# Weight casts in 48 pieces, and three smaller reorderings, in an eight-core FFN–attention–FFN kernel

## The chip, the cores and the metric

One Trainium2 chip; the kernel runs as the same program on 8 cores, each core with its own sequence of 2048 tokens and with all of the weights. The metric is device time of the slowest core, in microseconds (us); the time of a kernel is the median of its runs.

## The reference, cut to what matters

```python
# x: (8, 2048, 1024) f32, one row of 8 for each core
x = x + 0.5 * ffn(layernorm(x), w_gate, w_up, w_down)      # int32 weights, dequantized by 1/127
x = x + attn(layernorm(x), Wq, Wk, Wv, Wo, omega, W1, b1, W2, b2, gamma, beta)
x = x + 0.5 * ffn(layernorm(x), w_gate, w_up, w_down)      # the same int32 weights again
# ffn:  h = silu(x @ w_gate.T) * (x @ w_up.T);  h @ w_down.T      (hidden 3072)
# attn: causal linear attention, 16 heads of 64, features phi of width 128:
#   phi(u) = exp(u @ omega.T - max) / sqrt(128) + 1e-6
#   out_t = sum_{s<=t} (phi(q_t).phi(k_s)) v_s / (sum_{s<=t} phi(q_t).phi(k_s) + 1e-6)
#   y = batch + out @ Wo;  i = gamma * norm(y) + beta;  attn = relu(i @ W1 + b1) @ W2 + b2
```

## The kernel before, in words

A core's 2048 tokens stand in SBUF as 16 tiles `x_tm` of 128 tokens by 1024, and are worked on in 4 blocks of 512 tokens (b = 0 to 3). All weights pass through a ring of 8 slots in SBUF (`ring`, 2048 bf16 columns by 128 partitions, 512 KB each). One slot feeds 16 matmuls of 128x128 by 512 columns (32 in the first pass, where two blocks share a slot). `slot_list` is the order of all slots.

The weights arrive in HBM as int32 or float32. A change of type in a transfer is made only by DMAs that POOL issues. For the gate, up and down weights, POOL loads each slot with a cast (`pool_program`, L706, L709, L720), PE uses it, and SP also stores it as bf16 (L657, into `gu_b` and `d_b`), to be loaded again later without a cast. For the attention's weights POOL issues whole casts from HBM to HBM, `q_b<-q_f`, `k_b`, `v_b`, `o_b` (L722 to L725, four slots each), then `w1_b` and `w2_b` (L730 and L732, sixteen slots each). From slot 36 on SP fills the ring with plain loads (L688), each as soon as the slot eight places ahead of it was used up by PE. Before the first q, k, v, o, w1 and w2 slot it waits for the semaphore of the cast (L673 to L684).

Order on PE (`pe_program`): wait for all five constants (L854), transposes of block 0; first pass: gate and up for blocks 0 and 1 in turns (`pair`, L765; 48 times 16 matmuls), down for both (L885); then gate/up and down for block 2 (`gu`, `down`), q, k, v of block 0; then gate/up and down of block 3 with the attention of block 0 spread between the matmul groups as 75 steps over 80 ticks; and so on, each further stage with an attention spread in it, to the last two FFN blocks, which run alone.

`down` and `w2` run as `row_groups` (L800): four PSUM banks, one for each 128 tokens, and one slot at a time for all four. Before, `down` waits for all 24 hidden tiles of the block (`s_h`, L828) and `w2` for all 32 (`s_relu`, L848) before the first matmul. A hidden tile is made by ACT (tanh, L953) and DVE (L1075, L1080).

The attention's steps (`pe_attn`, L567, and the like for ACT, DVE and POOL) use four more PSUM banks `a_ps`: P (projections), T (transposed features, `pe_ftr` L438, read by `act_fme` L461), M1 (scores `pe_scores` L485, masked by `dve_mask` L496, also block transposes) and M2 (outputs). Every fourth item the finished 128x512 output is transposed into M1 (`pe_otr`, L547) and read by `act_oev` (L556). Since M1 is also the scores' bank, PE first waits for the last mask (L592), and the scores after it wait for `act_oev` (L575).

Start of the program: SP's queue has x tiles 0 and 2, the identity, x 4 and 6, then mask, b1, gamma/beta and b2 (L643 to L651); ACT's has x 1, 3, 5, 7; POOL issues slots 0 to 7 and omega, and then makes the reciprocal standard deviations (`pool_rstd`, L268) that DVE's normalization (L294) waits for.

Of the kernel before, what the change touches and what calls it, by code (L numbers as in the profile page):

```python
# [27 lines left out]
RING = 8  # L28
# [12 lines left out]
def build():  # L41
# [29 lines left out]
    with es:  # L71
# [27 lines left out]
        phalf = sbuf("phalf", 1, F32)  # L99
        bst = sbuf("bst", 24, F32)  # L100
# [17 lines left out]
        s_const = sem("s_const")  # L118
        s_om = sem("s_om")
# [427 lines left out]
        def pe_otr(e, g):  # L547
            o = (g % 2) * 512
            e.wait_ge(s_scl, 4 * g + 4)
            for j in range(4):  # L550
                r = e.transpose(M1_BF[:, j * 128:(j + 1) * 128],  # L551
                                aotm[:, o + j * 128:o + (j + 1) * 128], ident[:, :])
            r.then_inc(s_otr, 1)

        def act_oev(e, g):
            b, c, k0 = g // 8, (g // 2) % 4, 4 * (g % 2)  # L556
            e.wait_ge(s_otr, g + 1)
            if g % 8 == 0:
                e.wait_ge(*((s_up, 72), (s_wo, 16), (s_v, 48), (s_v, 64))[b])
            e.copy(o_buf[b][:, :].rearrange("p (k t) -> p k t", k=8)  # L560
                   [:, k0:k0 + 4, c * 128:(c + 1) * 128],
                   M1_BF[:, 0:512].rearrange("p (k t) -> p k t", k=4)).then_inc(s_oev, 1)
# [4 lines left out]
        def pe_attn(e, b, s):  # L567
            i, t0 = s // 2, 32 * b
            if s % 2 == 0:
                if i < 32:  # L570
                    pe_proj(e, t0 + i)
                if 0 <= i - 3 < 32:

                    if i >= 9 and (i - 1) % 4 == 0:
                        e.wait_ge(s_oev, 8 * b + (i - 1) // 4 - 1)  # L575
# [3 lines left out]
            else:  # L579
                if 0 <= i - 1 < 32:  # L580
                    pe_ftr(e, t0 + i - 1)
# [60 lines left out]
        def sp_program(e):  # L642
# [3 lines left out]
            for t in (4, 6):  # L646
                e.dma_start(xt(t), xin[t * 128:(t + 1) * 128, :]).then_inc(s_x[t], 16)
# [18 lines left out]
            for n in range(SL_GU2, len(slots)):  # L666
# [6 lines left out]
                if n == SL_GU2 + 24 + 12:  # L673
                    e.wait_ge(s_cq, 16)
                if n == SL_GU2 + 24 + 12 + 4:
                    e.wait_ge(s_ck, 16)
                if n == SL_GU2 + 24 + 12 + 8:
                    e.wait_ge(s_cv, 16)
                if n == SL_GU2 + 24 + 12 + 12 + 36 + 4:
                    e.wait_ge(s_co, 16)  # L680
                if n == SL_GU2 + 24 + 12 + 12 + 36 + 16:
                    e.wait_ge(s_cw1, 16)
                if n == SL_GU2 + 24 + 12 + 12 + 36 + 16 + 16:
                    e.wait_ge(s_cw2, 16)  # L684
# [15 lines left out]
            e.wait_ge(s_const, 16 * 5)  # L700
            e.wait_ge(s_out, 16 * 20)

        def pool_program(e):
# [18 lines left out]
            e.dma_start(q_b, q_f, max_dma_last_dim=8192).then_inc(s_cq, 16)  # L722
            e.dma_start(k_b, k_f, max_dma_last_dim=8192).then_inc(s_ck, 16)
            e.dma_start(v_b, v_f, max_dma_last_dim=8192).then_inc(s_cv, 16)
            e.dma_start(o_b, o_f, max_dma_last_dim=8192).then_inc(s_co, 16)  # L725
            for j in range(4):
                pool_ln_rstd(e, LN2, 0, j)
            for j in range(4):
                pool_ln_rstd(e, LN1, 3, j)
            e.dma_start(w1_b, w1_f, max_dma_last_dim=8192).then_inc(s_cw1, 16)  # L730
            e.wait_ge(s_up, 72)
            e.dma_start(w2_b, w2_f, max_dma_last_dim=8192).then_inc(s_cw2, 16)  # L732
            for b in range(NB):
                pool_attn(e, b)
                if b in (1, 2):
# [5 lines left out]
                e.wait_ge(s_const, 80)  # L741
# [8 lines left out]
        def pe_program(e):  # L750
# [49 lines left out]
            def row_groups(lhs, n_slots, done, evicted, n0, side):  # L800
# [25 lines left out]
            def down(n_h, n0, side):  # L826

                e.wait_ge(s_h, n_h)  # L828
                row_groups(big, 6, s_d, s_dx, n0, side)
# [17 lines left out]
            def w2(b, side):  # L847
                e.wait_ge(s_relu, 32 * (b + 1))  # L848
                row_groups(big, 8, s_w2, s_w2x, 8 * b, side)
# [4 lines left out]
            e.wait_ge(s_const, 80)  # L854
# [88 lines left out]
        def act_program(e):  # L943
# [47 lines left out]
            for t in (1, 3, 5, 7):  # L991
                e.dma_start(xt(t), xin[t * 128:(t + 1) * 128, :]).then_inc(s_x[t], 16)
            e.wait_ge(s_const, 80)
# [331 lines left out]
```

## Time and profile before

| what | value |
|---|---|
| median of 3 runs | 1969.36 us (1969.16 to 1970.22) |
| the profiled execution, as timed | 1970.61 us |
| its span, slowest core (core 6) | 1969.0 us; the eight cores 1959.7 to 1969.0 |
| PE busy | 1817.1 us, 92% |
| DVE, ACT, POOL busy | 777.7, 533.1, 164.3 us |
| HBM read and written, one core | 311.12 MB and 52.43 MB |

The page gives busy time of each engine, then the span in 40 slices of 49.2 us with the busy tenths, the granted PE clock and the load of the 16 DMA engines. PE is the engine that everything runs for; where it isn't busy, the list of waits says what ended its idle time. The rows on which the prediction rests are in the section after the next.

### The profile page before, as it was taken

The page shows a single profiled execution, that of the slowest core. Times are in us where ns is not written, and L with a number is a line of the kernel's source. Part 1 is how long each engine was busy: PE and PEld are TensorE (multiplying, and loading weights), DVE is VectorE, ACT ScalarE, POOL GpSimd, SP SyncE. Part 2 cuts the span into 40 slices and gives each one's busy share as a digit, 9 for nine tenths or more (in the row PEclk, how much of TensorE's full clock was granted, in tenths as well). Part 3 has the DMA queues.
Part 4 walks back from the last instruction along what each step waited for, and adds up shares of the span by engine and source line. Part 5 has one row for each costly group of instructions (what it writes and reads, how often), then busy time and mean ns, then how long its engine had stood idle before and what let it go on. Part 6 is the DMA issues. An engine that isn't in the chain of part 4 may idle for free.

```text
span 1969.0 us, 31216 instructions; the slowest of 8 cores (1959.7 to 1969.0 us)
## 1 busy us (share of the span) xinstructions
PE 1817.1 (92%) x9903; PEld 884.2 (45%) x10096; DVE 777.7 (40%) x1697; ACT 533.1 (27%) x1137; POOL 164.3 (8%) x312
## 2 busy tenths in 40 slices
PE   0999998976679899999999999999999999999999
PEld 0444444432235454555444445445555444444444
DVE  2453215510037654455556342356642320242241
ACT  0221001200115432654323253134435122020110
POOL 1110000000000002011300000030000200000000
PEclk9999999998889999999999999999999999999999
DMA  9667999899993334333444344444335444444543
GB/s 220 189 150 146 193 144 164 209 162 160 163 209 130 107 123 148 129 117 114 135 150 133 117 171 138 141 139 138 128 132 174 149 150 146 154 147 146 193 157 107
DMA packets 81563, 296.32 MB, mean 150 GB/s; under 512 B 8960, under 2 KB 9088, under 8 KB 81408
## 3 DMA queue, kind: packets, MB, share of 16 engines
q1 hardware_dynamic: 69264, 248.11, 39.0%
q0 software_dynamic: 11568, 44.11, 16.3%
q10 hardware_dynamic: 576, 2.10, 0.4%
q8 instruction: 90, 1.47, 0.3%
q14 instruction: 65, 0.53, 0.1%
HBM read 311.12 MB, written 52.43 MB: 185 GB/s over the span
## 4 chain that ended last, share of the span: by engine, by line
PE 84%; DMA 11%; issue 2%; DVE 1%; ACT 1%; SPq 0%; another core or an unknown queue 0%; DVEq 0%; ACTq 0%; POOL 0%; POOLq 0%
PE d_ps L774 31%; PE d_ps L811 27%; PE d_ps L791 15%; DMA ring<-gu_b 4%; DMA ring<-k_b 2%; DMA ring<-d_b 2%; PE a_ps L885 2%; PE d_ps L885 2%; DMA b2r_s<-b2r 2%; PE a_ps L444 1%; PE a_ps L302 1%; PE a_ps L491 1%; PE a_ps L410 1%; PE a_ps L409 1%; PE a_ps L551 0%
## 5 line engine op out<-in xcount | busy, mean ns | idle before, releaser
L811 PE MATMUL d_ps<-ring,big 128*128 128x512 bf16 x2118 | 491.9, 384 | 35.7 <-DMA ring<-d_b 20.1
L811 PEld LDWEIGHTS d_ps<-ring,big 128*128 128x128 bf16 x2176 | 209.0, 99 | 275.3 <-issue 51.8
L953 ACT ACTIVATE th_t<-d_ps 128x512 f32<-128x512 f32 x192 | 115.2, 600 | 629.7 <-PE d_ps L774 626.8
L774 PE MATMUL d_ps<-fmX,ring 128*128 128x512 bf16 x1122 | 263.8, 383 | 11.9 <-DMA ring<-gu_b 7.7
L774 PE MATMUL d_ps<-fmZ,ring 128*128 128x512 bf16 x1124 | 257.8, 382 | 10.3 <-DMA ring<-gu_b 8.7
L1075 DVE SCALAR_TENSOR_TENSOR th_t<-th_t,d_ps 128x512 f32<-128x512 f32 x192 | 131.7, 686 | 252.0 <-ACT th_t L953 251.8
L427 ACT ACTIVATE ftm<-a_ps,nmax 128x128 bf16<-128x128 f32 x512 | 146.5, 369 | 234.6 <-DVE nmax L417 230.5
L774 PEld LDWEIGHTS d_ps<-fmZ,ring 128*128 128x128 bf16 x1152 | 111.1, 98 | 138.0 <-issue 15.2
L774 PE MATMUL d_ps<-fmY,ring 128*128 128x512 bf16 x753 | 168.1, 379 | 2.1 <-ACT fmY L311 1.4
L774 PEld LDWEIGHTS d_ps<-fmX,ring 128*128 128x128 bf16 x1152 | 110.0, 99 | 133.7 <-issue 16.7
L791 PE MATMUL d_ps<-fmY,ring 128*128 128x512 bf16 x622 | 149.8, 392 | 20.4 <-DMA ring<-k_b 10.3
L791 PE MATMUL d_ps<-fmX,ring 128*128 128x512 bf16 x623 | 142.4, 379 | 0.9
L1080 DVE SCALAR_TENSOR_TENSOR big<-d_ps,th_t 128x512 bf16<-128x512 f32 x168 | 116.2, 692 | 50.3 <-PE d_ps L774 44.7
L985 ACT ACTIVATE big<-d_ps,b1c_s 128x512 bf16<-128x512 f32 x128 | 88.6, 692 | 136.1 <-PE d_ps L791 135.6
L417 DVE TENSOR_REDUCE nmax<-a_ps 128x4 f32<-128x512 f32 x128 | 88.0, 688 | 94.2 <-PE a_ps L410 93.6
L774 PEld LDWEIGHTS d_ps<-fmY,ring 128*128 128x128 bf16 x768 | 75.0, 98 | 91.4 <-issue 1.5
L483 POOL CAST sb<-Sf 128x130 bf16<-128x130 f32 x120 | 39.6, 330 | 867.7 <-PE a_ps L522 655.7
L791 PEld LDWEIGHTS d_ps<-fmY,ring 128*128 128x128 bf16 x640 | 61.8, 100 | 93.0 <-issue 31.9
L976 ACT ACTIVATE qkv<-d_ps 128x512 bf16<-128x512 f32 x64 | 38.3, 598 | 208.3 <-PE d_ps L791 208.3
L1107 DVE SCALAR_TENSOR_TENSOR x_tm<-d_ps,x_tm 128x512 f32<-128x512 f32 x48 | 32.8, 690 | 151.4 <-PE d_ps L811 150.9
L791 PEld LDWEIGHTS d_ps<-fmX,ring 128*128 128x128 bf16 x640 | 60.8, 98 | 66.9
L466 ACT COPY ffm<-a_ps 128x512 bf16<-128x512 bf16 x128 | 76.0, 594 | 44.5 <-PE a_ps L522 42.8
(88 smaller groups left out, 1538.5 us busy)
## 6 DMA issues: line engine op xcount, KB each, us to landing
ring<-gu_b SPq DMA_DIRECT2D x144, 512.0 KB, 3.8
ring<-w_b SPq DMA_DIRECT2D x128, 512.0 KB, 3.6
ring<-d_b SPq DMA_DIRECT2D x72, 512.0 KB, 3.5
w_b<-w_f POOLq DMA_DIRECT2D x2, 8192.0 KB, 138.2
ring<-gu_i POOLq DMA_DIRECT2D x24, 512.0 KB, 7.5
gu_b<-ring SPq DMA_DIRECT2D x24, 512.0 KB, 7.3
ring<-q_b SPq DMA_DIRECT2D x16, 512.0 KB, 3.5
ring<-k_b SPq DMA_DIRECT2D x16, 512.0 KB, 4.0
```

What stands on the lines that cost most here:

```text
L417: e.tensor_reduce(nmax[:, (t % 2) * 4:(t % 2) * 4 + 4], P_PS[:, :].rearrange("p (a b) -> p a b", a=4), axis=AX.X, op=ALU.max, negate=True) ...
L427: r = e.activation(ftm[:, o + j * 128:o + (j + 1) * 128], P_PS[:, j * 128:(j + 1) * 128], AF.Exp, bias=nmax[:, (t % 2) * 4 + j:(t % 2) * 4 ...
L466: e.copy(ffm[:, o:o + 512], T_BF[:, 0:512]).then_inc(s_fme, 1)
L483: e.tensor_copy(state_of(sb, t), state_of(Sf, t)).then_inc(s_sb, 1)
L774: r = e.matmul(d_ps[bank][:, :], ring[:, so + g * 1024 + k * 128:so + g * 1024 + (k + 1) * 128], xT[:, k * 512:(k + 1) * 512], start=(k == ...
L791: r = e.matmul(d_ps[bank][:, :], ring[:, so + j * 1024 + k * 128: so + j * 1024 + (k + 1) * 128], xT[:, k * 512:(k + 1) * 512], start=(k = ...
L811: r = e.matmul(d_ps[t][:, :], lhs[:, o:o + 128], ring[:, so + i * 512:so + (i + 1) * 512], start=(s == 0 and i == 0), stop=(s == n_slots - ...
L885: r = e.matmul(acc[:, :], (big, qkv)[t // 4][:, o:o + 128], ring[:, so + i * 512:so + (i + 1) * 512], start=(s == 0 and i == 0), stop=(s = ...
L953: e.activation(th_t[:, (n % 2) * 512:(n % 2 + 1) * 512], d_ps[2 * (n % 2)][:, :], AF.Tanh, scale=TANH_SC).then_inc(s_tanh, 1)
L985: e.activation(big[:, f * 512:(f + 1) * 512], d_ps[f % 4][:, :], AF.Relu, bias=b1c[:, f:f + 1]).then_inc(s_relu, 1)
L1075: e.scalar_tensor_tensor(th_t[:, o:o + 512], th_t[:, o:o + 512], 1.0, d_ps[2 * (n % 2)][:, :], ALU.add, ALU.mult).then_inc(s_gm, 1)
L1080: e.scalar_tensor_tensor(dst, d_ps[2 * (n % 2) + 1][:, :], H_SC, th_t[:, o:o + 512], ALU.mult, ALU.mult).then_inc(s_h, 1)
```

## The change

What it does: (1) the casts of the attention's weights become 48 DMAs of one slot each, issued by POOL one at a time: 11 among the loads of the first pass, 8 at every third pair of block 2's gate/up, 5 in its down, 4 in q and k of block 0, 19 in the steps of the attention of block 0 and one after it; SP waits for 16 per piece. (2) At the start SP sends x 0 and 2 and the four small constants first; x 4 to 7 follow once x 2 has landed; b2 is sent at slot 12 under a semaphore of its own; x 8 to 15 go out later. POOL sends slot 0, then slot 1 once x 2 has landed and slots 2 to 7 and omega once x 3 has. PE and ACT wait for four constants instead of five, and ACT runs one tanh on a single column while it waits. (3) `down` and `w2` wait for their input four tiles at a time, slot by slot, in the first half. (4) The attention's output transposes go to the second half of bank T, before the feature transposes of the step; PE waits there for `act_fme` instead of the mask, and the next feature transposes wait for `act_oev`.

```diff
@@ pe_ftr
+            i = t % 32 + 1
+            if i % 4 != 0 and i >= 9:
+                e.wait_ge(s_oev, 8 * (t // 32) + i // 4 - 1)
@@ pe_otr
             e.wait_ge(s_scl, 4 * g + 4)
+            e.wait_ge(s_fme, 32 * (g // 8) + min(4 * (g % 8) + 7, 32))
             for j in range(4):
-                r = e.transpose(M1_BF[:, j * 128:(j + 1) * 128],
+                r = e.transpose(T_BF[:, 512 + j * 128:512 + (j + 1) * 128],
@@ pe_attn, even step
-                    if i >= 9 and (i - 1) % 4 == 0:
-                        e.wait_ge(s_oev, 8 * b + (i - 1) // 4 - 1)
@@ pe_attn, odd step
+                if i >= 8 and i % 4 == 0:
+                    pe_otr(e, 8 * b + i // 4 - 2)
                 if 0 <= i - 1 < 32:
                     pe_ftr(e, t0 + i - 1)
...
-                if i >= 8 and i % 4 == 0:
-                    e.wait_ge(s_am, t0 + min(i - 2, 32))
-                    pe_otr(e, 8 * b + i // 4 - 2)
@@ pool_attn
+                if b == 0 and s % 4 == 1:
+                    cast_piece(e)
@@ sp_program
             e.dma_start(ident[:, :], idb_in).then_inc(s_const, 16)
-            for t in (4, 6):
-                e.dma_start(xt(t), xin[t * 128:(t + 1) * 128, :]).then_inc(s_x[t], 16)
             e.dma_start(maskji[:, :], msk_in).then_inc(s_const, 16)
             e.dma_start(b1c[:, :], b1c_in).then_inc(s_const, 16)
             e.dma_start(gbc[:, :], gbc_in).then_inc(s_const, 16)
-            e.dma_start(b2r[:, :], b2r_in).then_inc(s_const, 16)
+            e.wait_ge(s_x[2], 16)
+            for t in range(4, 8):
+                e.dma_start(xt(t), xin[t * 128:(t + 1) * 128, :]).then_inc(s_x[t], 16)
             for n in range(SL_GU2):
-                if n in (2, 4):
-                    for t in range(4 * (n // 2) + 4, 4 * (n // 2) + 8):
+                if n in (5, 7):
+                    for t in range(4 * (n // 2), 4 * (n // 2) + 4):
                         e.dma_start(xt(t), xin[t * 128:(t + 1) * 128, :]).then_inc(s_x[t], 16)
+                if n == 12:
+                    e.dma_start(b2r[:, :], b2r_in).then_inc(s_b2r, 16)
...
-                    e.wait_ge(s_cq, 16)
+                    e.wait_ge(s_cq, 64)
@@ new
+        def cast_piece(e):
+            if n_cast[0] < len(pieces):
+                dst, src, i, done = pieces[n_cast[0]]
+                n_cast[0] += 1
+                e.dma_start(dst[i], src[i], max_dma_last_dim=8192).then_inc(done, 16)
@@ pool_program
-            for n in range(2):
+            e.dma_start(slot(0), slots[0][0], max_dma_last_dim=8192).then_inc(s_lc[0], 16)
+            e.wait_ge(s_x[2], 16)
+            e.dma_start(slot(1), slots[1][0], max_dma_last_dim=8192).then_inc(s_lc[1], 16)
+            e.wait_ge(s_x[3], 16)
+            for n in range(2, RING):
                 e.dma_start(slot(n), slots[n][0], max_dma_last_dim=8192).then_inc(s_lc[n], 16)
             e.dma_start(omT[:, :], omD_in).then_inc(s_om, 16)
-            for n in range(2, RING):
-                e.dma_start(slot(n), slots[n][0], max_dma_last_dim=8192).then_inc(s_lc[n], 16)
...
+                if n % 5 in (0, 2):
+                    cast_piece(e)
+            for i in range(N_GU):
+                if i % 2 == 0 and i < 8:
+                    pool_ln_rstd(e, LN2, 0, i // 2)
+                if i in (9, 11, 13, 15):
+                    pool_ln_rstd(e, LN1, 3, (i - 9) // 2)
+                if i % 3 == 0:
+                    e.wait_ge(s_up, 48 + i)
+                    cast_piece(e)
+            for i in range(5):
+                e.wait_ge(s_d, 96 + 8 * i + 4)
+                cast_piece(e)
+            for i in range(4):
+                e.wait_ge(s_qk, 4 * i + 1)
+                cast_piece(e)
             for b in range(NB):
                 pool_attn(e, b)
+                if b == 0:
+                    cast_piece(e)
@@ row_groups, hf == 0, at each slot
+                        if made and hf == 0:
+                            e.wait_ge(made, n_made + 4 * (s + 1))
@@ pe_program, first pass, down
-            e.wait_ge(s_h, 48)
...
+                    if hf == 0:
+                        e.wait_ge(s_h, first_pass.index((1, 4 * s + 3)) + 1)
@@ act_program
-            for t in (1, 3, 5, 7):
+            for t in (1, 3):
                 e.dma_start(xt(t), xin[t * 128:(t + 1) * 128, :]).then_inc(s_x[t], 16)
-            e.wait_ge(s_const, 80)
+            e.wait_ge(s_half, 1)
+            e.activation(warm[:, :], phalf[:, :], AF.Tanh).then_inc(s_warm, 1)
+            e.wait_ge(s_const, 64)
```

## Rows read from the trace of the kernel before

**Rows 1.** The page: busy tenths and granted PE clock in 40 slices of 49.2 us.

```profile
PE   0999998976679899999999999999999999999999
PEclk9999999998889999999999999999999999999999
```

**Rows 2.** PE's waits, whole span: line, what ended it, total us, times, longest.

```profile
PE a_ps L302 <- DMA b2r_s<-b2r: 44.4, 1, 44.4
...
PE d_ps L811 <- DVE big L1080: 9.9, 6, 3.5
...
PE a_ps L551 <- DVE amT L501: 6.3, 6, 1.8
...
PE d_ps L811 <- ACT big L985: 2.1, 2, 1.3
PE d_ps L885 <- DVE qkv L1080: 1.5, 1, 1.5
```

**Rows 3.** The chain that ended last, 0 to 60 us: start us, us, what.

```profile
6.59 37.54 DMA b2r_s<-b2r
```

**Rows 4.** Timeline, 0 to 60: start us, us, engine line op out<-in xcount [idle before <-releaser].

```profile
3.44 3.21 POOL L709 DMA_DIRECT2D ring<-gu_i  x6
...
9.69 0.57 POOL L273 TENSOR_TENSOR rstd<-veps,phalf 128x1 f32<-128x1 f32 x1
...
15.46 0.79 DVE L294 TENSOR_SCALAR lntm<-x_tm,mv,rstd 128x1024 bf16<-128x1024 f32 x1
...
16.17 0.69 DVE L263 BATCH_NORM_STATS2 bst<-x_tm 128x6 f32<-128x512 f32 x1
...
45.47 1.28 ACT L311 ACT_TABLE_LOAD   x1 [45.47 <-PE a_ps L302]
...
50.67 8.34 PE L774 MATMUL d_ps<-fmX,ring 128*128 128x512 bf16 x31 [2.35 <-ACT fmX L311]
```

**Rows 5.** DMA issues of the page: KB each, us from issue to landing.

```profile
o_b<-o_f POOLq DMA_DIRECT2D x1, 2048.0 KB, 102.1
...
gbc_s<-gbc SPq DMA_DIRECT2D x1, 8.0 KB, 32.6
```

**Rows 6.** PE's timeline, 300 to 600: the stages around the casts.

```profile
300.38 3.62 PE L885 MATMUL d_ps<-ring,big 128*128 128x512 bf16 x16
...
307.29 7.07 PE L774 MATMUL d_ps<-fmZ,ring 128*128 128x512 bf16 x31
314.20 0.61 PE L302 MATMUL a_ps<-ident,lntm 128*128 128x128 bf16 x8
...
407.90 13.97 PE L811 MATMUL d_ps<-ring,big 128*128 128x512 bf16 x63 [1.16 <-DVE big L1080]
...
561.74 5.30 PE L774 MATMUL d_ps<-fmX,ring 128*128 128x512 bf16 x16 [3.54 <-DMA ring<-gu_b]
...
578.89 1.91 PE L774 MATMUL d_ps<-fmX,ring 128*128 128x512 bf16 x8
```

**Rows 7.** DMA queues, 390 to 550 us: packets, MB, share of 16 engines.

```profile
q0 software_dynamic: 3333, 13.59, 64.9%
q1 hardware_dynamic: 3331, 12.14, 33.0%
```

**Rows 8.** DMA rate, 580 to 620 us, one value for each us (no cast under way).

```profile
GB/s 311 295 352 291 332 242 385 414 401 430 381 344 115 12 266 246 0 0 205 320 0 0 156 369 8 0 205 320 16 0 119 381 25 0 74 356 94 0 20 295
```

**Rows 9.** A window, 90 to 160 us: busy us (instructions) by engine, PEclk, DMA share, GB/s.

```profile
90.00:160.00 70.00, 69.63 (x343) 32.69 (x349) 35.39 (x55) 16.00 (x24) 9.66 (x18) 1.00 0.66 143
```

**Rows 10.** POOL's timeline: issues of a cast, and a state copy in the attention.

```profile
255.20 0.62 POOL L725 DMA_DIRECT2D o_b<-o_f  x1
...
595.44 0.30 POOL L483 CAST sb<-Sf 128x130 bf16<-128x130 f32 x1 [3.82 <-PE a_ps L517]
```

**Rows 11.** PE's timeline and the window around the start of `down` of block 0, third stage.

```profile
1085.14 1.86 PE L811 MATMUL d_ps<-ring,big 128*128 128x512 bf16 x4 [3.53 <-DVE big L1080]
...
1050.00:1100.00 50.00, 46.04 (x268) 22.86 (x271) 26.17 (x65) 15.10 (x41) 2.33 (x8) 0.93 0.36 116
```

More of the change, by code:

```diff
@@ L99, in build @@
         phalf = sbuf("phalf", 1, F32)
+        warm = sbuf("warm", 1, F32)
         bst = sbuf("bst", 24, F32)
@@ L118, in build @@
         s_const = sem("s_const")
+        s_b2r = sem("s_b2r")
+        s_warm = sem("s_warm")
         s_om = sem("s_om")
@@ L561, in act_oev @@
                    [:, k0:k0 + 4, c * 128:(c + 1) * 128],
-                   M1_BF[:, 0:512].rearrange("p (k t) -> p k t", k=4)).then_inc(s_oev, 1)
+                   T_BF[:, 512:1024].rearrange("p (k t) -> p k t", k=4)).then_inc(s_oev, 1)
         def pe_attn(e, b, s):
@@ L673, in sp_program @@
                 if n == SL_GU2 + 24 + 12:
-                    e.wait_ge(s_cq, 16)
+                    e.wait_ge(s_cq, 64)
                 if n == SL_GU2 + 24 + 12 + 4:
-                    e.wait_ge(s_ck, 16)
+                    e.wait_ge(s_ck, 64)
                 if n == SL_GU2 + 24 + 12 + 8:
-                    e.wait_ge(s_cv, 16)
+                    e.wait_ge(s_cv, 64)
                 if n == SL_GU2 + 24 + 12 + 12 + 36 + 4:
-                    e.wait_ge(s_co, 16)
+                    e.wait_ge(s_co, 64)
                 if n == SL_GU2 + 24 + 12 + 12 + 36 + 16:
-                    e.wait_ge(s_cw1, 16)
+                    e.wait_ge(s_cw1, 256)
                 if n == SL_GU2 + 24 + 12 + 12 + 36 + 16 + 16:
-                    e.wait_ge(s_cw2, 16)
+                    e.wait_ge(s_cw2, 256)
                 if n == SL_GU2:
@@ L699, in sp_program @@
                                 xt(t)[:, hf * 512:(hf + 1) * 512]).then_inc(s_out, 16)
-            e.wait_ge(s_const, 16 * 5)
+            e.wait_ge(s_const, 64)
             e.wait_ge(s_out, 16 * 20)
+        pieces = ([(q_b, q_f, i, s_cq) for i in range(N_QK)]
+                  + [(k_b, k_f, i, s_ck) for i in range(N_QK)]
+                  + [(v_b, v_f, i, s_cv) for i in range(N_V)]
+                  + [(o_b, o_f, i, s_co) for i in range(N_O)]
+                  + [(w1_b, w1_f, i, s_cw1) for i in range(N_W1)]
+                  + [(w2_b, w2_f, i, s_cw2) for i in range(N_W2)])
+        n_cast = [0]
+        def cast_piece(e):
[3 more added lines that the diff above has]
+                e.dma_start(dst[i], src[i], max_dma_last_dim=8192).then_inc(done, 16)
         def pool_program(e):
             e.memset(phalf[:, :], -0.5).then_inc(s_half, 1)
-            for n in range(2):
+            e.dma_start(slot(0), slots[0][0], max_dma_last_dim=8192).then_inc(s_lc[0], 16)
[3 more added lines that the diff above has]
+            for n in range(2, RING):
                 e.dma_start(slot(n), slots[n][0], max_dma_last_dim=8192).then_inc(s_lc[n], 16)
             e.dma_start(omT[:, :], omD_in).then_inc(s_om, 16)
-            for n in range(2, RING):
-                e.dma_start(slot(n), slots[n][0], max_dma_last_dim=8192).then_inc(s_lc[n], 16)
             e.wait_ge(s_half, 1)
@@ L721, in pool_program @@
                             max_dma_last_dim=8192).then_inc(s_lc[n % RING], 16)
[L722 to L732, printed above, removed]
+                if n % 5 in (0, 2):
[14 more added lines that the diff above has]
+                cast_piece(e)
             for b in range(NB):
                 pool_attn(e, b)
+                if b == 0:
+                    cast_piece(e)
                 if b in (1, 2):
@@ L739, in pool_program @@
                     pool_rstd(e, sti_no(b) + j, 1e6)
-                e.wait_ge(s_const, 80)
+                e.wait_ge(s_b2r, 16)
                 e.wait_ge(s_y, 8 * (b + 1))
@@ L798, in column_groups, with row_groups @@
                         side()
-            def row_groups(lhs, n_slots, done, evicted, n0, side):
+            def row_groups(lhs, n_slots, done, evicted, n0, side, made=None, n_made=0):
                 for hf in range(2):
@@ L826, in down @@
             def down(n_h, n0, side):
-                e.wait_ge(s_h, n_h)
-                row_groups(big, 6, s_d, s_dx, n0, side)
+                row_groups(big, 6, s_d, s_dx, n0, side, s_h, n_h - 24)
             def q_part(b, xT, side):
@@ L847, in w2 @@
             def w2(b, side):
-                e.wait_ge(s_relu, 32 * (b + 1))
-                row_groups(big, 8, s_w2, s_w2x, 8 * b, side)
+                row_groups(big, 8, s_w2, s_w2x, 8 * b, side, s_relu, 32 * b)
             def attn(b, ticks):
                 return spread(lambda bb, s: pe_attn(e, bb, s), b, ticks)
-            e.wait_ge(s_const, 80)
+            e.wait_ge(s_const, 64)
             for j in range(4):
```

2 lines of the change are left out of this document (1 added, 1 removed).

## The prediction

> **What bounds the kernel now.** I read the page's slices first, then PE's waits, then PE's timeline where the slices are thin. PE is busy in 9 tenths nearly everywhere and its clock is granted in full, but for the first slice and slices 7 and 9 to 12, which cover some 300 to 600 us [rows 1]. The waits name the causes: 44.4 us before the first instruction, for the b2 row; 9.9 us at the start of `down` for DVE's last hidden tile; 6.3 us before the output transposes for the mask; 2.1 us before `w2` for ACT [rows 2]; between them PE stalls for ring slots, as the one of 3.54 us at 561.74 [rows 6]. So PE sets the time, and each microsecond of PE idle time saved is one of the span, unless the next thing is late.
>
> Undisturbed, 16 matmuls (one slot) take 3.45 us (two of them from 300.38 to 307.29), and one block transpose between them adds 0.45 [rows 6]. With that each stage has an ideal. All sums are for core 6, the slowest.
>
> **Start.** PE's first instruction waits for the constants' queue alone: b2 was issued at 6.59 us and landed 37.54 later [rows 3]. It leaves the condition. Gamma/beta, the last constant that stays in it, landed 32.6 us after its issue [rows 5], with x 4 to 6 and x 5, 7 and the first cast loads ahead of it or beside it. In the changed order only x 0 and 2 stand ahead, and from the landing of x 2 (about 13.9) on, slots 1 to 7 beside it. I put the constants at 20 to 24 us.
>
> But POOL is moved too. It waits for x 3, which is in by 16.2 at the latest (its statistics start then), and then issues six slots, 3.2 us, and omega, about 0.5 [rows 4]. Only after that, at 20.0, does it make block 0's reciprocal deviations, which it made from 9.3 on before. Chain: 0.8 to the first (add and power, 0.57 for the latter), DVE's normalization 0.8 (21.6), then for tiles 2 and 3 statistics (two of 0.69, overlapping, plus aggregation: 1.6) and normalization in turns: 23.2, 24.0, 25.6, 26.4, POOL again, 27.2 [rows 4]. PE's last transposes 0.9, ACT's copy 1.0: first matmul at 29.3, against 50.67 [rows 4]. The table load of 1.28 us on ACT [rows 4] is gone behind the wait, but no longer on this chain. Gain 21.4; I take 21.5. Ends: constants at 30 (each of the four behind one slot's cast) leave 15; x 3 in at 14 gives 24.
>
> x 4 to 7 and slots 2 to 7 then alternate. Before, eight slots and as many tiles were done about when b2 landed, at 44.1 [rows 3], from about 8 on: 4.5 us for one of each. So x 4 is in at about 26 and x 7 at 40, each wanted some 3 us later. Cover is thin; I charge 1 us, up to 4.
>
> **First pass with 11 casts.** Its DMA share is 0.66 [rows 9], with 0.4 casts to come per 6.9 us slot, each about 4 us of all 16 engines (0.649 of 160 us for 13.59 MB, at 0.524 MB for a piece: 4.0 [rows 7]): 1.6 us, 0.23 of share. It fits at 0.89, and the loads are issued seven slots before use. Nothing is lost; at the worst 3 us, if a load waits behind two pieces. The slot-wise wait before its `down` (L885) gains the 1.5 us that stand there [rows 2].
>
> **The stages around the casts.** Block 2's gate/up took 407.90 − 307.29 = 100.6 us; ideal 24 x 3.45 + 8 x 0.45 = 86.5; 14.1 lost. Down, q, k and v are 24 slots, 82.9 us; they ended at 561.74 − 3.54 = 558.2, so took 150.3; 67.4 lost. The next gate/up lost 20.7 − 9.6 (2.5 slots and three attention steps) = 11.1 to 578.89 [rows 6]. Together 92.6 us, for slots that were late and for the half clock that follows (slices at 8 tenths [rows 1]).
>
> Why the slots were late: while a cast was under way both queues moved as many packets, 3333 and 3331 [rows 7]. The ring so got 12.14 MB in 160 us, a slot in 6.9 us where PE wants one in 3.45; a piece took 6.17. With no cast, the refill at 580 to 592 ran near 350 GB/s [rows 8], 1.5 us a slot. A piece is therefore harmless if the rest of its interval refills the ring.
> - Gate/up of block 2, a piece per 10.8 us: 6.17/6.9 + 4.6/1.5 = 4.0 slots against 3 used. Full ring.
> - Down, 6.9 us: 0.9 + 0.5 = 1.4 against 2. Five pieces: −3.1 slots.
> - q and k, same rhythm, the first three: −1.9.
> - At k's 13th group the fourth is issued, and the attention's steps 1, 5 and 9 have nothing to wait for on POOL: four pieces in a row, 24.7 us; ring 3.6 slots, PE 6.9: −3.3.
> - From step 13 on, four steps are 8.8 us (an item of two steps takes 4.13 [rows 10], 75 steps over 80 ticks): 0.9 + 1.8 = 2.7 against 2.1. It recovers.
>
> Sum −8.3 slots against 7 ahead: 1.3 slots short at 3.4 us each, 4.5 us, and one half-clock piece, 1.5: 6 us, around v of block 0. Ends: 0 (the ring refilled a little quicker) and 28 plus 6 for the clock, 34 (no slot ahead counts). I take 6, near the low end, since by the refill's row the ring is full when down begins [rows 8].
>
> The Trainium skill (DMA: Bandwidth & Descriptors, "Anatomy of one DMA") gives a software-issued DMA about 2.0 us fixed beside its bytes. For 42 more DMAs that would be an estimated 84 us of cast queue. The rows speak against it in a queue that is kept full: four casts of 2048 KB queued together ended 102.1 us after the last issue [rows 5], 6.4 us per 512 KB, much as the 6.17 within one of 8192 KB [rows 7], so size hardly enters. Since the engines stay free in such a gap, the sum would be no other.
>
> **Down and w2 by slots.** Of the 9.9 us [rows 2] the 1.16 before 407.90 [rows 6] is counted; 8.7 are left. A bank is free two or three groups later than now asked, 1.7 to 2.6 us of cover; only the longest, 3.53 [rows 11], keeps about 0.4: gain 8.3. The half clock beside it (0.93 of 50 us at full clock is 6.8 us at half, 3.4 us of work [rows 11]) goes too. `w2`: 2.1. The added waits, one per slot in the first half, are met long before: 0, at most 1.
>
> **Output transposes.** They leave the mask's wait, 6.3 us [rows 2]. New: `s_fme`, which the feature transposes of that step want anyway, and `s_scl`, which `pe_out` of that step wants too; queued behind them now are the feature transposes. If DVE's tail is late these start up to 0.9 us later, 32 times. I take 5, near the removed wait, since `pe_out` met the same semaphore a few transposes later; ends −3 and 7.
>
> **Sum.** 21.5 − 1 + 1.5 + 92.6 − 6 + (8.3 + 3.4 + 2.1 + 5 = 18.8) = 127.4 us. Span 1969.0 − 127.4 = 1841.6; the profiled execution was timed 1.6 above its span, but the median of runs, 1969.36, is only 0.4 above it. Forecast 1842.0.
>
> **Rivals.**
> (a) *The ring has no reserve*: it isn't full when down begins, since the last loads and stores of the first pass run beside casts. Then all 8.3 slots cost 3.4, 28, and the clock 6: 34 instead of 6, 1870. For it: with 11 casts added the first pass leaves a tenth of the engines free. Against: block 2's gate/up, 86 us with refill to spare, lies between.
> (b) *Pieces cost what they cost*: pacing gives no refill, as one piece waits until the last is done. The 92.6 us lay on 48 pieces; the 29 from down on (5, 4, 19, 1) at 32 pieces' 78.5, 2.45 each, 71 us instead of 6: 1907. Against: [rows 8].
> (c) *Slower*: POOL is held at each issue of a cast in the attention until the queue has room, and its state copies and deviations, which PE needs, come late. POOL has 8.8 us per piece, so it decides from 8.8 + 127/20 = 15.2 us an issue; at 16, 20 x 7.2 = 144 us are lost: 1986. Against: with three casts queued, an issue took 0.62 us [rows 10]. The skill (same page, "SWDGE vs HWDGE vs iDMA") says GpSimd's descriptor writes are locked out while VectorE is in a two-port mode, and the attention is where DVE has such short bf16 operations. No row here shows an issue beside them.
> (d) *The start isn't won as meant*: each small constant still waits behind one cast packet for each of its own, as gamma/beta's 32.6 us [rows 5] may come from; with POOL's chain behind that, half the gain, 1842 + 10 = 1852.
>
> **How the numbers follow.** Forecast 0.68; (a) 0.15; (b) 0.06; (c) 0.02; (d) 0.09. The likeliest case has 1832 to 1860 by the ends of its terms, not all at once. The range adds (d) and (a): 1830 to 1870. A measurement tells about 0.2%, 4 us, from no change: faster 0.97, same 0.01, slower 0.02.
>
> **What would show it.** PE's first matmul at 29 (POOL's first power at 20). Block 2's gate/up without a wait for a slot, 86.5 us. One or two slot waits around v of block 0 and none after. No wait for the mask before the output transposes. Clock in full beyond 50 us but for one or two short stretches. What would make it wrong: late slots through all of block 0's attention, or PE waiting for `act_oev` or DVE's tail at every fourth item.

## The result, and the profile after

| | before | changed |
|---|---|---|
| median | 1969.79 us (4 runs, 1969.16 to 1971.32) | 1839.42 us (4 runs, 1837.99 to 1840.47) |
| ratio | | 0.9337, 95% interval 0.932 to 0.9353 |
| span of the slowest core | 1969.0 us (core 6) | 1838.3 us (core 3) |
| spans of all cores | 1959.7 to 1969.0 | 1833.1 to 1838.3 |

The kernel became 130.4 us faster; forecast were 127.4 and a time of 1842.0. Executions in which the cores of one die show a lower clock in all of their work are left out of the comparisons below, which leaves two in x3 and in x11 and no ratio there, so that these two are compared by the span of the profiled execution. The chips differ by a few us (the kernel before took 1971 to 1978 on the later ones), so times from different chips are compared by their ratio to the kernel before on the same chip: a ratio of 0.001 is 2.0 us. "Tail" below is the time from the start of block 3's gate/up to the end.

The page of the changed kernel, slices of 46 us:

```profile
PE   4999999999999999999999999999999999999999
...
PEclk9999999999999999999999999999999999999999
DMA  9999986999876843334444544443354444444643
```

Slices 7 and 9 to 12 [rows 1] have no dent left, and the clock is granted in full. The first five rows of PE's waits answer to [rows 2]; five more of 1.2 us and less follow them, none of them for a DMA:

```profile
PE a_ps L305 <- DVE lntm L297: 24.3, 4, 21.0
PE d_ps L811 <- DMA ring<-gu_b: 2.8, 2, 2.4
PE a_ps L412 <- ACT ftm L430: 1.5, 4, 0.7
PE d_ps L811 <- ACT fmY L314: 1.4, 1, 1.4
PE d_ps L811 <- ACT fmX L314: 1.2, 1, 1.2
```

The wait for b2 is gone, and what ends the first wait is now DVE's normalization. The timeline of the start (start us, us, engine line op) answers to [rows 4] and shows who holds DVE up:

```profile
15.27 3.18 POOL L737 DMA_DIRECT2D ring<-gu_i  x6
18.38 0.60 POOL L738 DMA_DIRECT2D omT<-omD  x1
18.93 0.31 POOL L273 TENSOR_SCALAR veps<-mv 128x1 f32<-128x1 f32 x1
19.39 0.57 POOL L276 TENSOR_TENSOR rstd<-veps,phalf 128x1 f32<-128x1 f32 x1
...
20.07 0.81 DVE L297 TENSOR_SCALAR lntm<-x_tm,mv,rstd 128x1024 bf16<-128x1024 f32 x1 [9.09 <-POOL rstd L276]
...
29.57 8.59 PE L811 MATMUL d_ps<-fmX,ring 128*128 128x512 bf16 x32 [1.25 <-ACT fmX L314]
```

DVE had been idle for 9.09 us, waiting for a number that POOL could have made at about 10, when the first tile's statistics were there. The stages of [rows 6], on PE's timeline after:

```profile
285.00 7.07 PE L811 MATMUL d_ps<-fmZ,ring 128*128 128x512 bf16 x32
...
371.45 41.60 PE L851 MATMUL d_ps<-ring,big 128*128 128x512 bf16 x192
412.89 27.79 PE L828 MATMUL d_ps<-fmY,ring 128*128 128x512 bf16 x128
440.52 13.98 PE L851 MATMUL d_ps<-ring,fmY 128*128 128x512 bf16 x64
454.33 3.62 PE L811 MATMUL d_ps<-fmX,ring 128*128 128x512 bf16 x16
...
468.79 2.82 PE L811 MATMUL d_ps<-fmX,ring 128*128 128x512 bf16 x8 [2.42 <-DMA ring<-gu_b]
```

Gate/up of block 2 takes 86.45 us (100.6 before), down to v 82.88 (150.3 before), both without a wait. The only late slots come right after v, 2.8 us on this core; three of the other seven cores have 0.6 to 2.1 us, four have none. A stretch of half clock (1.2 instead of 2.4 GHz) from 469.6 to 473.0 us follows on core 3 and costs 1.7 us. Core 0 has neither: its tail is 1379.4 us, that of core 3 1384.0, and that of core 6 in the kernel before 1410.8 (from 558.2).

### The profile page after: what moved, and what is told of

Same layout as the page of the kernel before. It is cut to its first block, busy times and chain, and to the rows that moved or that the text cites. A ratio compares the mean times of both kernels' runs of the same rounds, so it can differ in the third digit from the quotient of the medians.

```text
span 1838.3 us, 31579 instructions; the slowest of 8 cores (1833.1 to 1838.3 us)
## 1 busy us (share of the span) xinstructions
PE 1798.1 (98%) x10096; PEld 879.3 (48%) x10096; DVE 777.5 (42%) x1697; ACT 533.1 (29%) x1138; POOL 186.3 (10%) x354
## 4 chain that ended last, share of the span: by engine, by line
PE 94%; DMA 2%; DVE 1%; issue 1%; ACT 1%; POOL 0%; DVEq 0%; ACTq 0%; POOLq 0%; SPq 0%
PE d_ps L811 35%; PE d_ps L851 31%; PE d_ps L828 18%; PE a_ps L923 2%; PE d_ps L923 2%; DMA ring<-gu_b 2%; PE a_ps L451 1%; PE a_ps L305 1%; PE a_ps L498 1%; PE a_ps L412 1%; DMA x_tm<-xin 1%; PE a_ps L413 1%; PE a_ps L463 0%; PE a_ps L524 0%; ACT ftm L430 0%
## 5 line engine op out<-in xcount | busy, mean ns | idle before, releaser
L811 PE MATMUL d_ps<-fmX,ring 128*128 128x512 bf16 x1152 | 266.4, 382 | 4.2 <-DMA ring<-gu_b 2.8
L811 PE MATMUL d_ps<-fmY,ring 128*128 128x512 bf16 x768 | 169.2, 379 | 1.4 <-ACT fmY L314 1.4
L828 PE MATMUL d_ps<-fmX,ring 128*128 128x512 bf16 x640 | 144.9, 379 | 0.0
L828 PE MATMUL d_ps<-fmY,ring 128*128 128x512 bf16 x640 | 144.1, 379 | 0.0
```

The source lines that it names most:

```text
L811: r = e.matmul(d_ps[bank][:, :], ring[:, so + g * 1024 + k * 128:so + g * 1024 + (k + 1) * 128], xT[:, k * 512:(k + 1) * 512], start=(k == ...
L828: r = e.matmul(d_ps[bank][:, :], ring[:, so + j * 1024 + k * 128: so + j * 1024 + (k + 1) * 128], xT[:, k * 512:(k + 1) * 512], start=(k = ...
```

## The experiments

Each is an edit of the changed kernel; the code shown is cut to what matters. In all, PE's stage starts were read from the timeline as above. x1 to x4 take back one part each. By the spans of the slowest cores they lose 90.3, 19.1, 15.6 and 4.6 us, 129.6 together, where the whole change gained 130.7.

**x1, the casts as before.**

```diff
+            e.dma_start(q_b, q_f, max_dma_last_dim=8192).then_inc(s_cq, 16)   # k, v, o alike
...
+            e.dma_start(w1_b, w1_f, max_dma_last_dim=8192).then_inc(s_cw1, 16)
+            e.wait_ge(s_up, 72)
+            e.dma_start(w2_b, w2_f, max_dma_last_dim=8192).then_inc(s_cw2, 16)
-                cast_piece(e)      # at all of its places
```

> The changed kernel, but with the casts as before: four of 2 MB and two of 8 MB at the old places. Start, slot-wise waits and output transposes stay new. My theory (each microsecond of cast contention costs the ring half its slots, and only pacing gives them back): the 92.6 us come back, less the 4 that the changed kernel still loses, so 1839.4 + 88 = about 1927 us. Rival (the start and the waits carry more than I gave them, the casts less): 1890 us or lower.

Measured: 1930.78 us, ratio 0.9785 (0.9768 to 0.9803); against 0.9337 that is 88 us. PE's waits:

```profile
PE d_ps L801 <- DMA ring<-gu_b: 20.6, 9, 3.7
PE d_ps L841 <- DMA ring<-d_b: 19.4, 8, 3.5
PE d_ps L818 <- DMA ring<-k_b: 9.7, 4, 3.6
PE d_ps L818 <- DMA ring<-q_b: 9.6, 4, 3.4
PE d_ps L841 <- DMA ring<-v_b: 9.1, 4, 3.1
```

These are 68 us of waits for slots, and the half clock between them makes up the rest (a mean clock of 0.987 over 1928.6 us is about 50 us at the lower level, or 25 us of work). The theory holds, and the casts carry two thirds of the gain.

**x5, 48 pieces, but not paced.** The same places as in x1, with 16, 16 and 16 pieces:

```diff
+            for i in range(16):
+                cast_piece(e)
...
+            for i in range(16):
+                cast_piece(e)
+            e.wait_ge(s_up, 72)
+            for i in range(16):
+                cast_piece(e)
```

> The changed kernel with its 48 pieces, but issued where the large casts of before were: 16 after the last load of the first pass, 16 after the reciprocal deviations, 16 once block 2's gate/up is done. Theory (pacing does it, the size of a DMA nothing): as with the large casts, about 1927 us. Rival (smaller DMAs let the ring's loads in between): clearly under 1900. Second rival (a fixed cost of about 2 us for each software-issued DMA, which stretches the cast queue by up to 84 us): the stalls last longer, 1940 or more.

Measured: 1921.2 us, ratio 0.9746 (0.9729 to 0.9764). Without the pace 81 of the 88 us are lost again; the intervals of x5 and x1 do not overlap, so the smaller DMAs by themselves are worth something, about 8 us. x5 takes away two things at once, the gaps between pieces and the eleven pieces that the changed kernel has already issued in the first pass; what the earlier start is worth without the gaps was not tested. Of the three expectations the first is right but for the 8 us. The queues over 390 to 490 us, x5 first, then x1, beside [rows 7]:

```profile
q0 software_dynamic: 2267, 8.28, 64.9%
q1 hardware_dynamic: 2274, 8.27, 34.2%
```

```profile
q0 software_dynamic: 2103, 8.55, 67.0%
q1 hardware_dynamic: 2107, 7.70, 31.9%
```

In both a packet of one queue goes with one of the other. With pieces the ring gets a slot in 6.3 us instead of 6.8 (0.524 MB of 8.27 or 7.70 in 100 us), and the cast queue needs 6.3 us for 512 KB instead of 6.1 (of 8.28 or 8.55). The same views count the packets under 512 B, of which the loads of a slot have their share: 501 of 4545 in x5, 243 of 4214 in x1. So each piece seems to bring such packets of its own, each of which lets one of the ring's through; this fits both numbers, but no run isolates it. The Trainium skill (DMA: Bandwidth & Descriptors, "Anatomy of one DMA") gives each software-issued DMA about 2.0 us of fixed cost. Between x1 and x5 the time per 512 KB grew by 0.2 us only, and the kernel became faster: in a queue that is kept full hardly any of such a cost is seen.

**x11, the pace kept, but four slots to a cast.**

```diff
+        pieces += [(w1_b, w1_f, 4 * i, s_cw1) for i in range(4)]      # 12 in all
...
+            if n % 4 == 0 and n // 4 < len(pieces):
+                dst, src, i, done = pieces[n // 4]
+                e.dma_start(dst[i:i + 4], src[i:i + 4], max_dma_last_dim=8192).then_inc(done, 16)
```

> The changed kernel with 12 casts of four slots each (2 MB), issued at every fourth of its trigger points, so that the mean pace is the same. Theory (the ring's reserve of seven slots bridges 25 us of contention, so the pace counts and not the piece): in gate/up no wait; in down, q, k and v somewhat more than with single pieces, some 5 us: 1844 us. Rival (only short pieces with a gap behind each keep the ring full): 1860 or more.

Measured: 1866.25 and 1866.86 us, beside 1971 for the kernel before; the profiled span is 1865.2, 27 us more than the changed kernel's. The expected time was wrong and the rival's was met, but the loss is not where either placed it. Block 2's gate/up had no late slot, and after it slots were late by 6.7 us, near the 5 foreseen: the reserve of the ring works as summed. The loss is in the first pass. PE's and POOL's timeline:

```profile
110.81 5.01 PE L809 MATMUL d_ps<-fmX,ring 128*128 128x512 bf16 x16 [11.98 <-DMA ring<-gu_i]
...
189.44 4.95 PE L809 MATMUL d_ps<-fmX,ring 128*128 128x512 bf16 x15 [7.11 <-DMA ring<-gu_i]
```

```profile
71.26 0.53 POOL L747 DMA_DIRECT2D ring<-gu_i  x1 [6.73 <-PE d_ps L809]
71.78 0.65 POOL L725 DMA_DIRECT2D q_b<-q_f  x1
77.82 0.54 POOL L747 DMA_DIRECT2D ring<-gu_i  x1 [5.39 <-PE d_ps L809]
```

Here the loads that PE waits for (`gu_i`, with a cast) stand in POOL's own queue. The one issued at 77.82, just behind q's four slots, is the load for which PE waits until 110.81; q's cast, issued at 71.78, took 35.6 us to land. And the reserve of the first pass is smaller than that of the later stages: a slot is kept until block 1 has used it, four pairs behind block 0, so its next load is issued only three slots before its use. In the changed kernel (the load of slot 11 on POOL, and its first use on PE):

```profile
76.79 0.54 POOL L749 DMA_DIRECT2D ring<-gu_i  x1 [5.49 <-PE d_ps L811]
```

```profile
97.63 3.62 PE L811 MATMUL d_ps<-fmX,ring 128*128 128x512 bf16 x16
```

That is a lead of 20.8 us, less than the 35.6 us of a cast of four slots. So where the loads are on POOL's own queue, a cast ahead of them has to land within their lead, which one slot did and four did not (two or three were not tried); where they are on SP's queue it was the pace that counted.

**x2, the start as before.**

```diff
+            for t in (4, 6):
+                e.dma_start(xt(t), xin[t * 128:(t + 1) * 128, :]).then_inc(s_x[t], 16)
             e.dma_start(maskji[:, :], msk_in).then_inc(s_const, 16)
...
+            e.dma_start(b2r[:, :], b2r_in).then_inc(s_b2r, 16)
...
             e.wait_ge(s_const, 64)
+            e.wait_ge(s_b2r, 16)
```

> The changed kernel, but with the start as before: order of tiles, constants and first loads on SP, ACT and POOL, and PE waits for b2 too. (The early tanh on ACT stays.) Theory: first matmul at about 50, 20 us later than the 29.6 of the changed kernel, nothing else moves: 1860 us. Rival (the early casts of the first pass then collide with the late tiles, or the start was partly hidden): 1870 or more, or under 1855.

Measured: 1858.02 us, ratio 0.9414 (0.9398 to 0.9431): 15 us by the ratios, 19.1 between the slowest profiled cores (1.3 of it in the tail). PE's timeline:

```profile
43.57 1.87 PE L305 MATMUL a_ps<-ident,lntm 128*128 128x128 bf16 x16 [43.57 <-DMA b2r_s<-b2r]
...
48.83 7.07 PE L805 MATMUL d_ps<-fmX,ring 128*128 128x512 bf16 x31 [1.36 <-ACT fmX L314]
```

The first matmul comes 19.3 us later than in the changed kernel, and the first pass then is 1.5 us shorter (its first two pairs are at the higher clock throughout, 7.07 us instead of 8.59), so that gate/up of block 2 starts at 302.7 against 285.0. From the first transpose to the first matmul are 5.3 us here and 6.3 in the kernel before, which lacks the tanh ahead of the wait. In the changed kernel DVE spreads PE's transposes out, and that 1.0 us does not show.

**x3, down and w2 wait for all of their input.**

```diff
+                e.wait_ge(s_h, n_h)
+                row_groups(big, 6, s_d, s_dx, n0, side)
-                row_groups(big, 6, s_d, s_dx, n0, side, s_h, n_h - 24)      # w2 and the first pass alike
```

> The changed kernel, but down and w2 wait for all of their input before the first matmul, as before. Theory: 1.5 (first pass) + 1.2 (block 2) + 8.3 + 2.1 + 3.4 of clock = 16 us: 1856 us, with the waits for DVE's last hidden tile back at some 10 us in the list. Rival (the half clock near 1085 has another cause, or the waits only moved the stall): 1851 or less.

Measured: 1855.51 and 1860.99 us; the span is 1853.9, 15.6 more than the changed kernel's. Among the cores without a late slot, the three of x3 end at 1850.7 to 1853.2 and the four of the changed kernel at 1833.1 to 1835.4, on average 17.5 us apart. The waits are back where they were:

```profile
PE d_ps L851 <- DVE big L1122: 10.8, 6, 3.5
PE d_ps L851 <- ACT big L1024: 2.1, 2, 1.1
```

The half clock is back too: on core 4 from 970.1 to 973.5 us, just behind a wait of 3.53 us for DVE at the start of block 0's down. Where the changed kernel has no such wait its clock is full (1.00 from 940 to 1000 us on cores 0, 3 and 4). So it came with the stall.

**x4, output transposes as before.**

```diff
+                    e.wait_ge(s_am, t0 + min(i - 2, 32))
+                    pe_otr(e, 8 * b + i // 4 - 2)
...
-                r = e.transpose(T_BF[:, 512 + j * 128:512 + (j + 1) * 128],
+                r = e.transpose(M1_BF[:, j * 128:(j + 1) * 128],
```

> The changed kernel, but the output transposes go to bank M1 after the mask's wait, as before. Theory: the 6.3 us of waits for the mask come back, less what had taken their place: 5 us, 1844 us. Rival (the new place costs nothing and more was hidden beside it, since the tail of the run gained about 3 us more than I had summed): 1847 us.

Measured: 1848.57 us, ratio 0.9363 (0.9348 to 0.9378), 5 us by the ratios, whose intervals overlap; the stages are sharper: from block 3's gate/up to the end 1385.7 us on core 5, which has no late slot there, against 1379.4. The 6.3 us are just the waits for the mask:

```profile
PE a_ps L554 <- DVE amT L504: 6.3, 6, 1.8
```

In the changed kernel no wait for `act_oev` and no other new wait of that size stands in their place.

**x7 and x9, no four pieces in a row.** x7 moves the three pieces of steps 1, 5 and 9 into block 2's gate/up (`if i in (4, 10, 16)`); x9 behind block 0's attention:

```diff
-                if b == 0 and s % 4 == 1:
+                if b == 0 and s % 4 == 1 and s > 12:
...
+                if b == 0:                  # x9, behind the rstd of block 0's inner norm
+                    cast_piece(e)
...
+                if b == 0:                  # x9, before the additions of b2
+                    e.wait_ge(s_qk, 28)
+                    cast_piece(e)
...
+                if b == 0:                  # x9, behind them
+                    e.wait_ge(s_v, 20)
+                    cast_piece(e)
```

> The changed kernel, but without the three pieces that follow at once on k's last one: steps 1, 5 and 9 of block 0's attention issue none, and three more are issued in block 2's gate/up. Theory (the run of four pieces emptied the ring): the waits for slots in the first pairs after v (2.8 us on the slowest core, none on four of the cores) go, and the half clock after them: 1836 us, 3 us less. Rival (those waits come from elsewhere): still there.

Measured: 1844.8 us, ratio 0.9348 (0.9331 to 0.9364): not faster. The waits after v are gone, and the tail is 1379.5 us on core 2. But on seven of the eight cores others came earlier, in down, q or v, 0.5 to 6.1 us in all; core 2 alone has none. PE's timeline, core 1:

```profile
409.31 3.61 PE L854 MATMUL d_ps<-ring,big 128*128 128x512 bf16 x16 [2.74 <-DMA ring<-d_b]
416.13 6.46 PE L854 MATMUL d_ps<-ring,big 128*128 128x512 bf16 x16 [3.21 <-DMA ring<-d_b]
```

So with 11 pieces in gate/up the reserve no longer lasts through down on every core.

> The changed kernel, but the three pieces of the attention's steps 1, 5 and 9 are issued after block 0's attention instead (one each beside wo, k and v of block 1), and none is added before. With three more pieces in block 2's gate/up the waits only moved from the pairs after v to the down before it (9.5 us on the slowest core). Theory: a reserve of slots is used up from gate/up to the end of v, so only fewer pieces in all before that point help: no wait for a slot at all, tail from block 3's gate/up 1379.4 us on every core, 1835 to 1836 us. Rival (any regrouping gives a wait somewhere else): waits for slots again on the slowest core, 1839 or more.

Measured: 1842.19 us, ratio 0.9345 (0.9328 to 0.9362). No core waits for a slot, as the theory says, but the time isn't less: the tail is 1384.1 us on core 5. A wait of 3.1 us stands in PE's list, on all eight cores; of the other kernels only x10, which has x9's edit, shows it. The instruction behind it is one of DVE's four normalizations. Durations are min/median/max; x9 first, then the changed kernel:

```profile
PE a_ps L366 <- DVE big L355: 3.1, 1, 3.1
```

```profile
L355 DVE TENSOR_SCALAR big<-big,mv,rstd x4: 792/807/10491, 647.3 to 649.7; 128x1024 bf16<-128x1024 f32 x4
```

```profile
L355 DVE TENSOR_SCALAR big<-big,mv,rstd x4: 792/807/2617, 650.5 to 652.9; 128x1024 bf16<-128x1024 f32 x4
```

POOL's timeline in x9 over the same time:

```profile
649.23 1.14 POOL L727 DMA_DIRECT2D w_b<-w_f  x2
650.39 9.26 POOL L786 TENSOR_TENSOR x_tm<-x_tm,b2r_s 128x1024 f32<-128x1024 f32 x4
```

The fourth normalization began at 649.7, while POOL issued my two casts, and ended at 660.2, just after POOL's four additions had ended at 659.65. PE waited 3.1 us for it, and a stretch of half clock (659.8 to 663.2) made that 4.7. In the changed kernel the additions begin at 652.40, before the fourth normalization (652.9), which then takes 2.6 us, as if it lost only the rest of the first of them. The longest of the four takes 10.48 to 10.50 us on all eight cores of x9 and of x10, and 2.61 to 2.63 on all eight cores of every other kernel from the changed one to x12. So the loss comes from the place of the casts and not from their number.

**x6 and x8, the deviations first.**

```diff
+            e.wait_ge(s_half, 1)
+            pool_ln_rstd(e, LN1, 0, 0)
+            pool_ln_rstd(e, LN1, 0, 1)
             e.wait_ge(s_x[2], 16)
...
+            pool_ln_rstd(e, LN1, 0, 2)      # between slots 2 and 3
...
+            pool_ln_rstd(e, LN1, 0, 3)      # between slots 3 and 4
```

x8 has also slot 1 at once behind slot 0, and x7's edit.

> The changed kernel, but POOL makes the reciprocal deviations of block 0 as soon as their statistics are there, between the first loads, and not after all eight of them. Theory (POOL's queue sets the first matmul, not the constants): first matmul at 21 to 22 us instead of 29.6. Whether all of it is kept depends on slot 1, whose cast landed at about 27: I expect a wait of 2 to 4 us for it before the second pair and a gain of 4 to 5 us in all, 1835 us. Rival (constants or tiles set the first matmul): no change, 1839.

Measured: 1836.49 us, ratio 0.9313 (0.9298 to 0.9327); the intervals touch, but the stages are plain. The first matmul is at 22.0 to 23.7 us, not 21 to 22, for now the constants end the wait (core 0):

```profile
PE a_ps L305 <- DMA gbc_s<-gbc: 15.7, 1, 15.7
PE d_ps L815 <- DMA ring<-gu_i: 5.1, 4, 2.3
```

So POOL's queue had set the start, and the constants are in at 15.7, not 20 to 24. On core 6 the 7 us stay (gate/up of block 2 starts at 278.0, against 285.0). Four cores have late slots in the first pass, 3.0 to 5.1 us; on core 0, the latest, gate/up of block 2 starts at 285.4, as in the changed kernel. Slot 1 was not what was late: of the four waits of core 0 three come at 131, 167 and 182 us. From 90 to 160 us the loads of these four cores take 17.6 to 19.7 us to land (medians), those of the four that never wait 15.1 to 16.9, and the lead is 20 us.

> Both: reciprocal deviations first and no run of four pieces; slot 1 is also issued at once behind slot 0. Theory: the gains add, and slot 1 is there in time: first matmul at 22 to 23 us, no wait for slots, 1830 us. Rival (slot 1 beside the first tiles delays them as much as it gains; later slots then bind): 1834.

Measured: 1837.51 us, ratio 0.9317 (0.9301 to 0.9334). With slot 1 at once the constants are in 4 us later than in x6 (gamma/beta at 19.8 on core 1) and the first matmul comes at 23.9 to 25.0 instead of 22.0 to 23.7; late slots as in x7 are there again, on core 1 2.1 us in down and 1.5 at q. The gains don't add.

**x10, x8's start with x9's late pieces.**

> The same, with block 0's reciprocal deviations made first and slot 1 issued at once. Theory: the first matmul at 24 to 25 us, of whose 5 us some 3 stay on the slowest core, since the cast loads of the first slots, beside which tiles 4 to 15 land, are late by then; with the tail free of waits 1832 us. Rival: the gain at the start is lost wholly on the slowest core, 1836.

Measured: 1838.93 us, ratio 0.9333 (0.9318 to 0.9347), where 1832 were expected and 1836 by the rival. On core 4 the start's gain is lost to 3.4 us of late first-pass slots, and the tail is 1385.6 us, for the reason of x9.

**x12, relief where the two causes are.** It has x8's start, nine casts in the first pass instead of eleven, none in steps 1, 5 and 9 of block 0's attention, and the five left over in block 1's attention:

```diff
-                if n % 5 in (0, 2):
+                if n % 5 in (0, 2) and n not in (10, 17):
...
+                if (b == 0 and s % 4 == 1 and s > 12) or (b == 1 and s in (1, 3, 5, 7, 9)):
```

> The start with block 0's reciprocal deviations first and slot 1 at once; nine casts instead of eleven in the first pass; none in steps 1, 5 and 9 of block 0's attention; the five left over are issued in steps 1 to 9 of block 1's attention, away from POOL's additions of b2. Theory 1 (the 4.7 us that the kernel with three late pieces lost beside wo, k and v came from one DVE instruction that ran 10.5 us because POOL went straight from two issues into its four additions): from block 3's gate/up to the end 1379.4 us on every core. Theory 2 (POOL's own queue is what is full in the first pass): with nine pieces no wait for a gate/up slot in the first pass, its down starting at 195 to 197 us on every core instead of 195 to 203. Together 1828 to 1831 us, ratio to before 0.929. Rival: the first pass loses its 5 us on the slowest core as before, 1835 us, ratio 0.932.

Measured: 1832.3 us, ratio 0.9264 (0.925 to 0.9278), clear of the changed kernel's 0.9337. No core waits for any slot; the spans are 1827.4 to 1830.7, the tail 1379.4 to 1379.9 us, and the first down starts at 195.8 to 199.0, on some cores 2 us later than expected. Both theories hold in this, though the engines are no emptier: from 90 to 160 us their share is 1.01, but the loads land in 10.7 to 12.7 us (medians of the eight cores). It is the fastest kernel of this study, by 7.6 us between the slowest profiled cores. The ratios would make it 14 us; but the kernel before took 1978 us on this chip, against 1970 where the changed kernel ran, so the 7.6 is the safer number.

## Why the prediction was right, point by point

**Start.** The step on POOL's queue was the one that mattered, and it held to a few tenths: POOL's first power at 19.4 (20), last normalization done at 27.2 (27.2), first matmul at 29.57 (29.3). x6 shows that it was this chain and not the constants. The estimate of the constants, 20 to 24, was wrong: 15.7. I had let slot 1 run beside them from the landing of x 2 on, but its issue is at 14.73 and its first packets come at 19.6 to 19.9, so they land before. The error cost nothing, being off the chain. The 1 us for late tiles was not needed. Block 2's gate/up starts 22.3 us earlier than before; forecast were 22.0.

**First pass.** Right in its result (no loss) and wrong in its size. I had 0.66 + 0.23 = 0.89 of the engines' time. A window of the changed kernel, beside [rows 9]:

```profile
90.00:160.00 70.00, 70.00 (x344) 32.46 (x342) 32.15 (x50) 15.00 (x23) 10.49 (x19) 1.00 1.03 198
```

The share is the time of all packets over that of 16 engines; above 1 it says that packets overlap, and by this measure nothing of the engines is left. The casts lengthen the loads beside them too. From issue to landing, in the same window, before and changed:

```profile
ring<-gu_i POOLq DMA_DIRECT2D x10, 512.0 KB, 7.3
ring<-gu_i POOLq DMA_DIRECT2D x10, 512.0 KB, 15.9
```

The step "so much share is left, so many casts fit" took each transfer's time as fixed when the engines fill. A second step was wrong as well: the loads of the first pass are issued not seven slots before use but three, some 20 us, since block 1 keeps each slot (x11 above). With 15.9 us to land, the changed kernel had 4 to 5 us to spare and not some 30; that nothing was lost there was partly luck. In x6 and x10 this small reserve eats some of the gain, and in x11 it was overrun.

**Stages around the casts.** 92.6 us to win, 6 to lose again: 86.6. x1 measures 88. The balance of slots (−8.3 against 7) foresaw one or two late slots near v of block 0; on the slowest core there are two, 2.8 us, just after it, and 1.7 of half clock, 4.6 in all by the tails (four cores have none). Rivals (a) and (b) are out: with no reserve there would have been 34 us, and without refill 71. But the balance flatters the stage before: it said 4.0 slots against 3 in gate/up, so that three more pieces would be borne; in x7 they were borne on one core of eight.

**Down and w2 by slots.** 1.5 + 1.2 + 8.3 + 3.4 + 2.1 = 16.5; x3 gives 15.6 between the slowest cores and 17.5 between cores without a late slot. **Output transposes:** 5; x4 gives 5 to 6.3, and the lower end, new waits in the place of the old, did not come.

**Rival (c)**, POOL held by its issues: an issue of a `w_b` piece took 0.51 to 0.63 us, in the attention as elsewhere. It is out; x9 shows a relative of it, with DVE as the one that is held. **Rival (d)** is out: the constants are in at 15.7.

**Sum.** 127.4 forecast, 130.4 measured (130.7 by the spans). By stages, up to block 2's gate/up 22.3 came for 22.0 forecast, from there to v 81.6 for 81.5, and in the tail 26.8 for 23.9. So nearly all of the 3 us more are in the tail, roughly: the late slots took 4.6 instead of 6, the transposes gave 6.3 instead of 5 (x4), and the waits of down and w2 about 1 more than I gave them (x3).

## What to carry to other kernels

When a program is moved, follow every queue that the moved step passes: the start here hung on POOL making four tiny numbers behind six DMA issues, visible beforehand in the durations of the old trace. Here a stream of large background DMAs took one packet for each packet of the just-in-time loads on the other queue. The cure was to cut it to one buffer's size and to issue each piece from the consumer's progress, so that the refill between two pieces exceeds what is used. Where the needed loads share the background's queue, count their lead in microseconds first, from the issue of a load to its use: what stands ahead of a load must land within it.

## What the runs showed of the hardware that I had not expected

- A DVE normalization of 128x1024 float32 from SBUF, 0.79 us by itself, ran 10.49 us when POOL issued two casts and then went through four two-input float32 additions (2.3 us each) without a gap (x9), and 2.6 us when it fell beside the first of them (changed kernel). The Trainium skill (GPSIMD Engine Reference, "Key points") says that GpSimd shares its SBUF interfaces with VectorE, with contention where DVE is in a two-port mode. The rows fit this if the normalization runs in such a mode, which no row shows; and here it is DVE that waits, through all four additions and not only one. Whether the issues or the additions started it was not separated.
- Casts in DMAs of 512 KB left the other queue more than those of 2 and 8 MB at the same one-to-one packets: a slot in 6.3 us against 6.8.
- With the 16 engines at 1.03 from 90 to 160 us the changed kernel's PE never waited for a slot there, while with PE 7 us earlier (x6) the same loads made 3.0 to 5.1 us of waits on four cores and none on the other four. Their loads take 17.6 to 19.7 us to land instead of 15.1 to 16.9; why, was not found.
